# Making the scores of attention units 0 to 4 tile by tile, behind one wait for all low parts

**Profile.** How to read it: one execution, slowest core, us unless ns; L and a number is a source line. 1 busy time by engine, 2 the same in 40 slices (tenths; PEclk the granted TensorE clock), 3 DMA queues, 4 the chain that set the end, 5 groups by cost and what they waited for, 6 DMA issues and landing times.

```text
span 1079.7 us, 21553 instructions
## 1 busy us (share of the span) xinstructions
PE 1061.3 (98%) x7484; PEld 709.3 (66%) x7484; DVE 799.0 (74%) x2012; ACT 738.9 (68%) x1833; POOL 185.0 (17%) x179
## 2 busy tenths in 40 slices
PE   6999999999999999999999999999999999999998
PEld 3444444447777777777777777777777777777764
DVE  7777877786777777777777777777777777777776
ACT  6856566656677777777787677777766666666662
POOL 1000202010001121212212212231000001144434
PEclk9999999999999999999999999999999999999999
DMA  7436668687868979868897897779668676868766
GB/s 279 142 78 180 151 208 210 172 251 193 195 170 205 207 177 243 211 160 219 229 213 183 198 249 175 192 208 232 172 132 210 133 157 182 229 173 221 220 166 171
DMA packets 318677, 207.67 MB, mean 192 GB/s; under 512 B 251888, under 2 KB 284912, under 8 KB 318064
## 3 DMA queue, kind: packets, MB, share of 16 engines
q1 hardware_dynamic: 295872, 179.51, 67.2%
q10 hardware_dynamic: 19344, 15.86, 4.6%
q0 software_dynamic: 3360, 11.01, 2.8%
HBM read 109.87 MB, written 34.60 MB: 134 GB/s over the span
## 4 chain that ended last, share of the span: by engine, by line
PE 92%; ACT 3%; DVE 3%; issue 1%; DMA 0%; SPq 0%; DVEq 0%
PE bank L753 83%; PE bank L944 9%; ACT arena L1333 1%; DVE arena L1428 1%; ACT arena L1347 1%; DMA arena<-x_dram 0%; ACT w_out L1137 0%; DVE XT L1506 0%; DVE bank L1731 0%; ACT arena L1286 0%; DVE arena L1612 0%; DVE XT L1855 0%; ACT arena L1282 0%; ACT arena L1130 0%; DVE arena L1702 0%
## 5 line engine op out<-in xcount | busy, mean ns | idle before, releaser
L753 PE MATMUL bank<-XT,arena 128*128 128x256 f16 (+2 forms) x1872 | 310.5, 314 | 0.3 <-DVE arena L1547 0.2
L753 PE MATMUL bank<-arena 128*128 128x512 f16 (+2 forms) x1136 | 269.2, 377 | 0.2 <-issue 0.2
L753 PEld LDWEIGHTS bank<-XT,arena 128*128 128x128 f16 (+1 forms) x1872 | 179.8, 98 | 108.5 <-issue 1.8
L1333 ACT ACTIVATE arena<-bank,neg_max 128x512 f32<-128x512 f32 (+3 forms) x256 | 132.9, 525 | 131.0 <-DVE neg_max L1731 131.0
L753 PE MATMUL bank<-ST,arena 128*128 128x256 f16 x1536 | 200.0, 273 | 1.8 <-DVE arena L1668 0.9
L753 PEld LDWEIGHTS bank<-arena 128*128 128x128 f16 x1136 | 110.9, 98 | 106.3 <-issue 0.4
L753 PEld LDWEIGHTS bank<-ST,arena 128*128 128x128 f16 x1536 | 148.4, 98 | 24.9 <-ACT arena L1286 3.4
L1731 DVE CUSTOM_DVE_ANT_0 bank<-bank,mask 128x512 f32<-128x512 f32 (+3 forms) x256 | 118.1, 515 | 31.7 <-PE bank L753 31.4
L1748 DVE SCALAR_TENSOR_TENSOR arena<-arena,inv_sum 128x512 f16<-128x512 f32 (+3 forms) x256 | 126.1, 553 | 6.6 <-ACT arena L1347 4.2
L1347 ACT ACTIVATE arena<-arena,inv_sum 128x512 f16<-128x512 f32 (+3 forms) x256 | 122.3, 554 | 0.0
L753 PE MATMUL bank<-K,Q 128*128 128x256 f16 (+3 forms) x788 | 115.0, 296 | 0.8 <-issue 0.5
(11 more groups left out here) (132 smaller groups left out, 1418.4 us busy)
## 6 DMA issues: line engine op xcount, KB each, us to landing
arena<-split_qk SPq DMA_DIRECT2D x64, 896.0 KB, 5.5
w_in<-attn_w_dram SPq DMA_DIRECT2D x64, 256.0 KB, 3.4
arena<-ffn_w_dram SPq DMA_DIRECT2D x8, 768.0 KB, 4.4
arena<-x_dram SPq DMA_DIRECT2D x20, 256.0 KB, 4.2
split_qk<-w_out SPq DMA_DIRECT2D x18, 256.0 KB, 6.0
parked_silu<-arena ACTq DMA_DIRECT2D x4, 1024.0 KB, 4.8
arena<-split_o SPq DMA_DIRECT2D x4, 1024.0 KB, 5.8
split_qk<-w_out ACTq DMA_DIRECT2D x14, 256.0 KB, 3.9
```

The lines of the kernel that those rows point to most:

```text
L753: mm = nc.tensor.matmul(out, stationary(a, k), moving(b, k), start=first and n == 0 and i == 0, stop=last and n == len(tiles) - 1 and i == ...
L1333: e = nc.scalar.activation(probs[:, at:at + width], SC[b_][:, col:col + width], ACT.Exp, bias=neg_max[:, i:i + 1], scale=-1.0, accum_out=r ...
```

**Starting point.**

| what | value |
|---|---|
| time, median of 3 runs | 1082.3 us (1081.97 to 1082.57) |
| the profiled execution, its own time | 1081.86 us |
| its span | 1079.7 us |
| TensorE matmul (PE) busy | 1061.3 us, 98% |
| VectorE (DVE) busy | 799.0 us, 74% |
| ScalarE (ACT) busy | 738.9 us, 68% |
| granted TensorE clock | 1.00 |
| PE busy in 274 to 286 us (units 0 and 1) | 11.27 of 12 us |
| PE busy in 298 to 310 us (units 2 and 3) | 11.62 of 12 us |
| PE busy in 322 to 334 us (unit 5 and after) | 11.96 of 12 us |

**Task.**

```python
xn = layernorm(x)                                  # x: 4 batches x 512 tokens x 512
q, k, v = xn @ W_Q + b_Q, xn @ W_K + b_K, xn @ W_V + b_V   # 16 heads of 128
scores = where(causal, q @ k.T / sqrt(128), -1e5)
s = softmax(scores) @ v @ W_O + b_O
g = silu((silu(xn @ gate.T * gate_s) * (xn @ up.T * up_s)) @ down.T * down_s)   # inner size 1408
out = x + s * g
```

**Change tried.** The scores of units 0 to 4 take the branch that the later units take: TensorE waits for the low parts of all queries and keys and then makes each tile whole. The matmuls of a unit's scores become 12 in place of 16, over the same columns.

```diff
@@ -1035,7 +1035,7 @@
                     project_out_tile(u - LAG, (1, 2, 3))
                 if u == NU - 2:
                     project_out_tile(u - LAG + 1)
-                scores(n, keys_hi_first=not out, v_sums=3 * p + (1 if opens else 3) if v and p not in OUT_BANK_PAIRS else 0)
+                scores(n, keys_hi_first=False, v_sums=3 * p + (1 if opens else 3) if v and p not in OUT_BANK_PAIRS else 0)
                 if u in LEADING_UNITS:
                     first_products(n + 1)
                 if u > 0:
```

**After the run.** New time over old: 1.0024, so close to no change.

The changed kernel took 1084.89 us, median of 13 runs (1084.09 to 1085.94); the kernel before took 1081.97 (1080.64 to 1083.69) beside it. The ratio is 1.0024, with a 95% interval of 1.0017 to 1.0031, so the kernel is slower by 1.8 to 3.4 us.

What follows compares the result with a forecast made beforehand. TensorE was taken to bound the kernel, in units 0 to 4 also waiting on ScalarE and VectorE. Unit terms 0 + 0.81 + 0.67 + 0.81 + 0 = 2.3 us on 1082.3 gave 1084.6 us, range 1083.2 to 1085.8.

Steps and rivals of the forecast that it cites:

- The sum by units: TensorE's delay ahead of the weighted values that no later wait takes up: 0 + 0.81 + 0.67 + 0.81 + 0 = 2.3 us.
- Scores made whole take 1.63 us: TensorE in unit 1: whole scores last 1.63 us, starting about 0.09 us after the low part, so values start 0.81 later.
- After unit 0, waits of 0.62 and 0.41 us take up the delay: TensorE in unit 1: p1 comes straight after unit 0's scores, and waits totalling 1.03 us take up the 0.94 us delay.
- unit 4 would cost nothing: Unit 4 has the same order as unit 0, so its delay of some 0.79 us should cost nothing.
- ScalarE copies p1 about as soon as it is there, so a later p1 delays the exponentials in full: After units 1 to 3: later p1 delays ScalarE's copy, exponentials, sums, splits and TensorE's next waits by 0.81, 0.67, 0.81 us.
- VectorE's maxima hardly move: VectorE in the changed units: its maxima were to hardly move; no size in us was given.
- Nothing gives it back later: After the changed units TensorE is busy throughout, so nothing of the 2.3 us is given back.

**Why the prediction was right, and what it had too small.**

The main cause: the change makes TensorE idle for 5.1 us in five units, where it was idle for 0.8 us, until the last low part of the keys is ready. In units 1 to 3, where the next head's first product p1 stands behind the weighted values, this delay reaches the next unit, because ScalarE then waits for p1 in the midst of its exponentials (2.6 us in three waits). That cost 2.52 us in the stretch from the first matmul of head 0's scores to that of unit 5's weighted values, 68.80 us before and 71.32 after. With the change in units 1 to 3 alone the same stretch was 2.46 us longer and the kernel took 1084.85 us; with it in units 0 and 4 alone, behind which p1 stands ahead of the weighted values, the stretch was 0.09 us longer and the time unchanged (ratio 0.9995, 0.9985 to 1.0005).

- **The forecast of 1084.6 us, from a loss of 2.3 us, against 1084.89 measured** held. The median loss was 2.92 us, the ratio's 2.6 us (1.8 to 3.4), and the trace has 2.52 us.
- **The sum by units** was 0, 0.81, 0.67, 0.81 and 0 us for units 0 to 4. The trace has 0.09, 0.85, 0.72, 0.87 and -0.01. Each of the three large terms was about 0.05 short: the scores began 0.15 us after the low part was ready, and not 0.09, as was assumed.
- **Scores made whole take 1.63 us:** this held to the hundredth (283.86 to 285.49 us in unit 1). The Trainium skill, in "TensorE: Matmul & The Clock Gate", section "Back-to-back issue gap", gives columns / 2.4 + 2.5 ns as the gap of a single matmul taken alone; by that the 12 matmuls with their 3,840 columns would take 1.63 us as an estimate, and the trace agrees. Its figure of about 131 ns for a matmul of 512 columns in a sustained stream of weight loads and matmuls isn't borne out: nine of them, each with its weight load, took 1.94 us from start to start of what follows (326.29 to 328.23 us), 216 ns each.
- **After unit 0, waits of 0.62 and 0.41 us take up the delay:** this held in the main: both waits were gone in unit 1 of the changed kernel, and 0.09 us of some 1.0 got through. The prediction added them up to 1.03 us, more than its 0.94 us of delay, and so put this term at 0. But they are waits of the weight loads, partly hidden under matmuls that still run: the matmuls themselves started 0.50 and 0.29 us late there, so only 0.79 us could be taken up. That unit 4 would cost nothing for the same reason held (-0.01 us).
- **ScalarE copies p1 about as soon as it is there, so a later p1 delays the exponentials in full:** this was the step that mattered, and it held: the copy got waits of 0.88, 0.81 and 0.88 us behind units 1 to 3. With that copy moved behind the exponentials, and TensorE's 5.1 us of gaps left as they were, the stretch fell from 71.32 to 69.47 us and the time to 1082.69 us. With p1 and p2 of the next head put ahead of the weighted values in all five units it fell to 69.47 as well. The Trainium skill speaks of such queues in "PSUM — Partial Sum Buffer", section "Engine vs sequencer instructions": those of ScalarE, VectorE and GpSimd "are strict FIFO". The trace agrees: the two exponentials behind the copy needed nothing of p1, and waited with it (0.88 us in the first of the three units).
- **VectorE's maxima hardly move:** this held: the first maximum began 1.10 us after the low part was ready (282.06 to 283.16 us) before the change, 1.14 us (283.71 to 284.85) after it.
- **Nothing gives it back later:** this held: from unit 5's weighted values to the end it was 749.84 us before and 749.86 after.
- **What the prediction left out** is that the gap has a price beside ScalarE's wait. With p1 and p2 ahead of the weighted values in all five units, the change still cost 1.28 us in the stretch (69.47 against 68.19 in the same order without it): the later waits can take up only as much as there is of them. The times alone don't show this price, as their intervals overlap.
- **That the form of the tiles is no part of the loss** was shown apart: the old 16 matmuls in their old order, held back by the same wait, gave a stretch of 71.63 us and 1085.35 us, no faster than the 12 whole ones (71.32).

**What to carry to other kernels.**

In this kernel a new idle gap on the busiest engine cost the delay that it gave to the work behind it, less what the later waits in the same chain could take up. Read what they can take up from the starts of the matmuls, not from the idle time of the weight loads, which came out too long (1.03 us for 0.79). So look at what the delayed work feeds: where a helper engine takes it up in the midst of its queue, all that stands behind in that queue is late, and the later waits stay as long as they were (here three gaps of some 1 us cost 2.46 us); where the helper had it in time, the waits shrink (two gaps of 2.0 us in all cost 0.09). Moving the copy behind the independent work, or its producer ahead of it, each brought the loss of 2.52 us down by 1.85.

**What the runs showed of the hardware.**

The start of one and the same instruction, the first matmul of head 0's scores, lay from 260.44 to 262.62 us in eight profiles whose programs are alike up to there. That spread of 2.2 us is nearly as large as the effect, while from unit 5's weighted values to the end seven of the eight lay within 749.77 to 749.86 us (the eighth 750.03). For a change this small, the interval between two instructions around it tells more than the span does. What makes the start scatter stays open.
